# Overflow rows of a sparse adjacency gather dealt to DMA engines by counted load

## The edit

The number of each overflow slot is computed on the chip. Each slot belongs to a DMA engine (engine_no, a constant). After the first stage the kernel counts the rows that each slot has over the 14 ordinary groups, sums the counts over the slots of one engine with a matmul, adds to a slot the number of earlier slots of the same engine, and ranks the 128 slots by this level. The overflow row of rank k goes to the slot whose level has rank k. The counts, three matmuls and the VectorE operations between them are new; the tables row_low, row_batch and over_slot are now bf16. The rows gathered are the same.

```diff
-        over_slot = sb("over_slot", [P, P])
+        over_slot = sb("over_slot", [P, P], BF16)
+        same_engine = sb("same_engine", [P, P], BF16)
+        level = sb("level", [P, 3])
...
-        row_low = sb("row_low", [P, TILES])
-        row_batch = sb("row_batch", [P, TILES])
+        row_low = sb("row_low", [P, TILES], BF16)
+        row_batch = sb("row_batch", [P, TILES], BF16)
...
+        engine_no = t_store[:, GROUPS - 2, 0:P]
+        engine_work = t_store[:, GROUPS - 2, P:2 * P]
+        work = junk[:].rearrange("p k i -> p (k i)")
+        row_flags, row_count = work[:, 0:W], work[:, W:W + 1]
+        level_rows, lower = work[:, P:2 * P], work[:, 2 * P:3 * P]
...
+        ps_level = ps_idx_bank[:, W + OT:W + OT + 1]
+        ps_level_free = ps_idx_bank[:, P:2 * P]
+        ps_lower = ps_idx_bank[:, 2 * P:3 * P]
...
-            nc.gpsimd.iota(over_slot[:], pattern=[[8, 2], [64, 2], [1, 8], [16, 4]], base=0, channel_multiplier=0,
+            nc.gpsimd.iota(engine_no, pattern=[[8, 2], [0, 2], [1, 8], [0, 4]], base=0, channel_multiplier=0,
...
+            def engines():
+
+                nc.vector.tensor_tensor(engine_work, ident[:], engine_no, ALU.mult).then_inc(engine_set, 1)
+                dve.wait_ge(engine_set, 1)
+                nc.vector.tensor_reduce(level[:, 0:1], engine_work, AX_X, ALU.add).then_inc(engine_set, 1)
+                dve.wait_ge(engine_set, 2)
+                nc.vector.tensor_scalar(same_engine[:], engine_no, level[:, 0:1], None, ALU.is_equal).then_inc(engine_set, 1)
+                dve.wait_ge(engine_set, 3)
+                nc.vector.tensor_tensor(engine_work, same_engine[:], before[:], ALU.mult).then_inc(engine_set, 1)
+                dve.wait_ge(engine_set, 4)
+                nc.vector.tensor_reduce(level[:, 1:2], engine_work, AX_X, ALU.add).then_inc(engine_set, 1)
+
+            def count_rows():
+
+                nc.vector.tensor_scalar(row_flags, ps_idx, 0.0, 1.0, ALU.not_equal, ALU.mult).then_inc(flagged, 1)
+                dve.wait_ge(flagged, 1)
+                nc.vector.tensor_reduce(level[:, 2:3], row_flags, AX_X, ALU.add).then_inc(flagged, 1)
+                dve.wait_ge(flagged, 2)
+                nc.vector.tensor_copy(row_count, level[:, 2:3]).then_inc(rows_counted, 1)
+
+            def slot_levels():
+
+                dve.wait_ge(engine_summed, 1)
+                dve.wait_ge(engine_set, 5)
+                nc.vector.tensor_tensor(level[:, 0:1], ps_level, level[:, 1:2], ALU.add).then_inc(level_ready, 1)
+                dve.wait_ge(level_ready, 1)
+                nc.vector.tensor_scalar(level_rows, ident[:], level[:, 0:1], None, ALU.mult).then_inc(level_spread, 1)
+
+            def lower_levels():
+                dve.wait_ge(level_free, 1)
+                nc.vector.scalar_tensor_tensor(lower, ps_level_free, level[:, 0:1], before[:], ALU.subtract, ALU.is_ge)\
+                  .then_inc(lower_ready, 1)
+
+            def number_slots():
+                dve.wait_ge(lower_counted, 1)
+                nc.vector.tensor_scalar(over_slot[:], ps_lower, -1.0, None, ALU.add).then_inc(over_slot_ready, 1)
...
+            engines()
             for w in range(W):
...
             keep_rows(W - 1)
+            count_rows()
             keep_pack(W - 1)
...
                 sum_part(g, 0)
+                if g == 0:
+                    slot_levels()
                 sum_part(g, 1)
                 if g == 0:
                     own_base()
                     over_marks()
+                    lower_levels()
                 elif g <= AT_ONCE:
                     scale(g - 1)
                 if g == 1:
+                    number_slots()
                     over_number()
...
+            pe.wait_ge(flagged, 1)
             for r in range(OT):
                 done = nc.tensor.matmul(ps_own_deg[:, r:r + 1], own_sum[:, r * P:(r + 1) * P], one[:], start=True, stop=True)
             done.then_inc(own_summed, 1)
+            pe.wait_ge(engine_set, 3)
+            pe.wait_ge(rows_counted, 1)
+            pe.wait_ge(own_deg_ready, 1)
+            nc.tensor.matmul(ps_level, same_engine[:], row_count, start=True, stop=True).then_inc(engine_summed, 1)
...
             make_support(0)
+            pe.wait_ge(level_ready, 1)
+            pe.wait_ge(level_spread, 1)
+            nc.tensor.matmul(ps_level_free, ones[:], level_rows, start=True, stop=True).then_inc(level_free, 1)
             pe.wait_ge(base_ready, 1)
...
             nc.tensor.matmul(ps_over_total, ones[:], over[:], start=True, stop=True).then_inc(over_ranked, 1)
+            pe.wait_ge(lower_ready, 1)
+            nc.tensor.matmul(ps_lower, ones[:], lower, start=True, stop=True).then_inc(lower_counted, 1)
```

More of the change, by code:

```diff
@@ L208, in build_program @@
         own_s_ready = sem("own_s_ready")
+        engine_set = sem("engine_set")
+        flagged = sem("flagged")
+        rows_counted = sem("rows_counted")
+        engine_summed = sem("engine_summed")
+        level_ready = sem("level_ready")
+        level_spread = sem("level_spread")
+        level_free = sem("level_free")
+        lower_ready = sem("lower_ready")
+        lower_counted = sem("lower_counted")
+        over_slot_ready = sem("over_slot_ready")
         over_ready = sem("over_ready")
```

## The program it belongs to

```python
def gnn(x, adjacency, W, b):
    a_hat = adjacency + jnp.eye(8192)
    dinv = jnp.sum(a_hat, axis=1) ** (-0.5)
    a_norm = dinv[:, None] * a_hat * dinv[None, :]
    return a_norm @ (x @ W.T + b)

out = layernorm(x + gnn(x, adj, W, b), eps=1e-5)   # x is 8192 x 128
```

## The kernel as it stood

| | |
|---|---|
| median of 3 runs | 299.62 us (295.79 to 300.66) |
| the profiled execution's own time | 297.91 us |
| its span on the slowest core (core 1) | 296.2 us |
| spans of the 8 cores | 284.1 to 296.2 us |
| busy share: TensorE, VectorE, ScalarE, GpSimd | 50%, 52%, 47%, 28% |
| DMA, mean over the span | 301 GB/s, 89.08 MB |
| chain that ended last: DMA, issue, TensorE, DMA issue on SyncE, VectorE | 53%, 13%, 12%, 9%, 8% |

### Its profile

How to read it: one execution, slowest core, us unless ns; L and a number is a source line. 1 busy time by engine, 2 the same in 40 slices (tenths; PEclk the granted TensorE clock), 3 DMA queues, 4 the chain that set the end, 5 groups by cost and what they waited for, 6 DMA issues and landing times.

```text
span 296.2 us, 3391 instructions; the slowest of 8 cores (284.1 to 296.2 us)
## 1 busy us (share of the span) xinstructions
PE 147.3 (50%) x875; PEld 98.9 (33%) x875; DVE 152.5 (52%) x283; ACT 139.9 (47%) x262; POOL 83.1 (28%) x104
## 2 busy tenths in 40 slices
PE   0153153647357454456737538764476425155940
PEld 0010010102113111144726538764475415045620
DVE  0131341558284869459676647744357433455451
ACT  1760564737465684143553443534347435534431
POOL 8000000000000008744362534573345441320012
PEclk9997555776857758555598597778957756555596
DMA  7999999999999937999999999999999999997202
GB/s 228 302 292 306 302 333 356 337 328 351 334 352 329 354 128 256 286 331 344 336 344 337 342 341 340 343 337 316 334 334 338 345 340 338 332 346 282 86 3 72
DMA packets 16344, 89.08 MB, mean 301 GB/s; under 512 B 2884, under 2 KB 5188, under 8 KB 6264
## 3 DMA queue, kind: packets, MB, share of 16 engines
q0 software_dynamic: 8784, 54.07, 53.8%
q1 hardware_dynamic: 7536, 34.74, 35.2%
HBM read 98.63 MB, written 0.52 MB: 335 GB/s over the span
## 4 chain that ended last, share of the span: by engine, by line
DMA 53%; issue 13%; PE 12%; SPq 9%; DVE 8%; POOL 2%; ACT 1%; DVEq 1%; POOLq 0%; ACTq 0%
DMA ring<-rest,row_at 33%; DMA ring<-own_t 19%; SPq L311 7%; PE ps_out L865 6%; PE ps_out L818 4%; DVE parts L621 2%; SPq L320 2%; DVE t_store L526 2%; PE ps_idx L860 1%; ACT junk L445 1%; POOL dinv L401 1%; POOL ring L394 1%; DVE base L569 0%; DVE base L573 0%; ACT ring L455 0%
## 5 line engine op out<-in xcount | busy, mean ns | idle before, releaser
L394 POOL DMA_INDIRECT ring<-rest,row_at x60 | 62.1, 1035 | 176.6 <-issue 114.7
L455 ACT ACTIVATE ring<-ring 128x1088 f32<-128x1088 f32 x60 | 66.5, 1109 | 69.2 <-DMA ring<-rest,row_at 66.8
L621 DVE TENSOR_REDUCE parts<-ring 128x1 f32<-128x960 f32 x60 | 68.3, 1149 | 40.4 <-DMA ring<-rest,row_at 31.4
L445 ACT ACTIVATE junk<-ring 128x1024 bf16<-128x1024 f32 x56 | 58.7, 1049 | 43.7 <-DMA ring<-own_t 43.7
L865 PE MATMUL ps_out<-support,t_store 128*128 128x128 f32 x240 | 51.1, 401 | 24.1 <-DVE support L638 24.1
L865 PEld LDWEIGHTS ps_out<-support,t_store 128*128 128x128 f32 x240 | 48.6, 309 | 26.4 <-issue 26.4
L818 PE MATMUL ps_out<-ring,hot 128*32 128x512 f32 x224 | 45.7, 959 | 0.1
L798 PE MATMUL ps_rank<-marks,before 128*128 128x4 bf16 x14 | 2.3, 164 | 51.5 <-DVE marks L491 51.3
L491 DVE TENSOR_SCALAR marks<-col_abs 128x4 bf16<-128x4 f32 x14 | 2.4, 169 | 47.1 <-ACT junk L445 47.1
L798 PEld LDWEIGHTS ps_rank<-marks,before 128*128 128x128 bf16 x14 | 1.4, 100 | 67.6 <-issue 67.6
L879 PE MATMUL ps_sup<-w_t_sb,x_t 128*128 128x128 f32 x30 | 9.3, 403 | 26.8 <-ACT x_t L462 26.8
(11 more groups left out here) (97 smaller groups left out, 131.7 us busy)
## 6 DMA issues: line engine op xcount, KB each, us to landing
ring<-own_t SPq DMA_DIRECT2D x28, 1024.0 KB, 28.8
own_block<-own_cols SPq DMA_DIRECT2D x4, 1024.0 KB, 30.9
ring<-rest,row_at POOLq DMA_INDIRECT x60
base<-x_own SPq DMA_DIRECT2D x1, 512.0 KB, 23.3
out<-base SPq DMA_DIRECT2D x4, 128.0 KB, 1.9
w_t_sb<-w_t SPq DMA_DIRECT2D x1, 64.0 KB, 16.3
bias<-b SPq DMA_DIRECT2D x1, 64.0 KB, 16.9
t_store<-own_t,row_at POOLq DMA_INDIRECT x1
```

What stands on the lines that cost most here:

```text
L394: nc.gpsimd.indirect_dma_start(out=a_load(g, h), out_offset=None, in_=rest[h], in_offset=bass.IndirectOffsetOnAxis(ap=row_at[:, g:g + 1], ...
L445: nc.scalar.activation(junk[:, k % 2], c_tile(k), ACT.Abs, accum_out=col_abs[:, k:k + 1])\
L455: nc.scalar.activation(share, share, ACT.Copy, accum_out=parts[:, g, H + h:H + h + 1])\
L621: nc.vector.tensor_reduce(parts[:, g, h:h + 1], a_part(g, h)[:, 0:V_COLS], AX_X, ALU.add)\
```

## Timing with the edit

Run time went down by 1.1%.

The changed kernel takes 295.38 us (median of 20 runs, 293.34 to 297.3) against 299.29 us (median of 20 runs of the kernel before): the ratio is 0.9886, with a 95% interval of 0.9863 to 0.991. Core 1 is the slowest core in every run of both whose cores are on record.

What follows compares the result with a forecast made beforehand. The prediction took the DMA engines as the gathers' limit, the fullest setting the end: 4.3 us saved, 0.3 us added, so 299.6 - 4.0 = 295.6 us. It forecast 295.5 us, range 291.0 to 299.5.

Steps and rivals of the forecast that it cites:

- the tail of the gathers came from uneven row counts and not from engines of unequal speed: End of the gathers: imbalance is at most 8 us; rival, unequal engine speeds with delayed sums, 302.6 us, slower by over 2% 0.05.
- round robin gives the fullest engine three overflow rows and the deal by level nearly none: Overflow rows of the gather: round robin adds three rows to the fullest engine, dealing by level adds nearly none.
- The estimate of 46 overflow rows: Gather on one core: about 28 marked rows per 128, 31 kept, so 46 overflow rows, three per engine.
- a row costs an engine 1.6 us: Gather at 334 GB/s: one row takes an engine about 1.6 us; three rows fewer save 4.8 us, counted as 4.3 us.
- The cut of 0.5 us: End of the fullest engine: its last rows already run faster than average, so 4.3 us is counted, not 4.8 us.
- the added operations hide behind the queued loads: Where the gathers begin: 3 to 4 us of added work hides behind some 29 us of queued transfers; 0.3 us added.
- every core gains alike: Across the cores: all gain equally, so the slowest ends 4 us sooner, at 295.6 us.
- nothing changes behind the last load: From the last load to the end of the kernel: the prediction's sum included no change in time.
- an even deal would end near 275 us: Gather tail on the slowest core: 3,310 KB from 265 us on, spread over all engines, would take 9.9 us.

## Afterwards

### Why the prediction was right, and which terms of its sum were off

The main cause: the end of the slowest core is set by the DMA engine with the most rows to gather, and the change took that engine of core 1 from 107 rows to 104. With the same instructions but the counted rows left out of the level, which is round robin again (108 rows), the kernel took 300.3 us, and with the counts turned round, so that overflow rows go to the most loaded engines (112 rows), 304.3 us, against 295.4 us with the change and 299.3 us before; the median span of core 1 went 293.6, 297.5, 298.5 and 302.5 us for 104, 107, 108 and 112 rows, 1.0 to 1.3 us a row. In the DMA records of the execution before, the last 4.2 us of the gathers are packets of three rows that follow one another alone, as the work of one engine.

- That the tail of the gathers came from uneven row counts and not from engines of unequal speed: right. The deal alone moved the end both ways, and the last packets, alone, took 309 ns at the median, as those of all engines do.
- That round robin gives the fullest engine three overflow rows and the deal by level nearly none: right for core 1. Its fullest engine got 3 of 52 and now gets 0. The estimate of 46 overflow rows was low for this core (52; 38 to 70 over the cores), but three per engine held there.
- That a row costs an engine 1.6 us, so 4.8 us, cut to 4.3 us because the last rows run faster: the term was too large as first priced. It was taken from the full rate of 334 GB/s over 16 engines, which is what a row costs when all engines get one more. The three rows gave 3.9 us on core 1, 1.3 us each, and the 8 rows between 104 and 112 cost 1.1 us each; why the two prices differ stays open. The cut of 0.5 us went the right way. (The sum gives 295.6 us; the forecast, 295.5 us, is 0.1 us below it.)
- That the added operations hide behind the queued loads, at 0.3 us: right in kind. Expected were 3 to 4 us with the waits; VectorE's stretch where the gathers begin grew by 1.0 us (10.29 us for 9.30 us), while the DMA share there stayed at 0.98 or more. With all of it in place but the counts left out, the kernel took 1.0 us more than before for one row more, which leaves next to nothing for the added work.
- That every core gains alike: this step failed. By median spans core 1 gained 3.9 us (297.5 to 293.6), core 2 4.6 us (285.0 to 280.4), but core 0 only 0.8 us (290.8 to 290.0) and core 7 0.4 us (289.8 to 289.4). On cores 0 and 7 the fullest engine lost 2 rows, 102 to 100, and stood close to the mean already (99.8 and 99.9). The forecast of the slowest core came out all the same because the cores that gained little were not among the slowest: core 3, next to core 1, gained 3.0 us (294.1 to 291.1). The prediction did not look at this, so that part was luck.
- That nothing changes behind the last load: the sum had no term for it. In the profiled executions the stretch from the last matmuls to the end took 11.5 us where it was 10.3 us, with the matmuls at 3.77 us for 2.02 us and a granted clock of 0.50 for 1.00. One profiled execution of the kernel before does not show whether this is so in the median; if it is, the gain in the gathers is larger than 3.9 us.
- That an even deal would end near 275 us: it could not be reached. Engine 14 of core 1 has 104 rows from the ordinary groups alone, 3 above the mean of 101.1, and the last load landed at 281.0 us in the profiled execution. Leaving all overflow rows out took only 1.0 us more off core 1.

The map from slots to engines that the level rests on is what the Trainium skill states in "DMA: Bandwidth & Descriptors", section "The descriptor swizzle", for a transfer to 128 partitions: the engine is 8 times the partition divided by 64, plus the partition divided by 4 modulo 8 (both divisions rounded down), so four neighbouring partitions share one. The runs agree: rows counted by this map, 104, 107, 108 and 112 on the fullest engine, order the spans of core 1, with 8.9 us between the first and the last.

### What to carry to other kernels

When a gather ends in a tail in which the DMA share steps down, count the rows that each engine gets, on every core, and look at the maximum: the mean can be right and the end still late. A few movable rows, placed last by a count made on the chip, buy what lies between the maximum with them and the maximum without them, and no more; here that was 3 rows of 107 on the core that sets the time. Price a row that moves to or from the fullest engine by the tail (1.0 to 1.3 us here), not by the full rate of all engines (1.6 us).

### What the runs showed of the hardware that was not expected

Gather packets take less time on average when other engines have ended, but most of them take the same time throughout. From the trace's DMA records of core 1 before, the times of an 8,192-byte gather packet, by when it started, counted back from the end of the last one:

```
                     mean     median   over 330 ns
20 to 100 us before  380 ns   309 ns       35%
 8 to 20 us before   355 ns   309 ns       22%
 0 to 8 us before    317 ns   309 ns        2%
```

So what goes away at the end are the long packets. After the change the three means are 384, 394 and 334 ns: the engines stay busy together longer. That the engines lengthen one another's packets fits both, and was not tested by itself. A row costs 3 x 380 + 413 (its first packet of 8,704 bytes) = 1.55 us by the means of the middle; by the medians, which are what nearly every packet takes at the end, it is 3 x 309 + 328 = 1.26 us. That rows moved onto the fullest engine cost less still, 1.1 us over 8 rows, would fit an earlier end of the others that speeds up the rows before it as well; this was not tested either.

The Trainium skill, "DMA: Bandwidth & Descriptors", section "Specifications", gives about 27 GiB/s per engine. The median packet here, 8,192 bytes in 309 ns, runs at 26.5 GB/s, or 24.7 GiB/s, a little below; with the mean of the middle, 380 ns, an engine gets 21.6 GB/s.

Empty slots are nearly free but not absent: 8,784 gather packets less 4 x 1,618 of rows and 52 of packed rows leave 2,260 of 4 bytes, each of 9 ns. Of these, 302 empty slots in four loads each and 76 in the load of packed rows account for 1,284; the other 976 equal 61 loads on 16 engines, and what they do is not shown. With the overflow rows left out, 52 more slots are empty in five loads, and there are 2,520 such packets, 260 more.
